# A graph-attention and routed-attention layer on one core: an undivided run of products in each group, wider small products and filling products at the start, another order in the drain

## The chip, the cores and the metric

The kernel runs on one core of a Trainium2 chip. The metric is device time in microseconds, the median of several executions. TensorE's products (PE in the profile) are started with a weight load (PEld) and a stream of columns; VectorE is DVE, ScalarE is ACT, GpSimd is POOL, and SP starts the large transfers.

## The reference, cut to what matters

128 graphs of 64 nodes with 384 features (8192 rows) go through three steps. First a graph attention over each graph's 64 nodes, masked by its adjacency matrix; then an attention in which only the 10 least-scored of 64 rows get their attention output, while the others get a mixed row; then a two-layer network of width 1536.

```python
x = x + gnn(layernorm(x), adj, adj, ...)          # W1..W4, 384x384
normed = ln(layernorm(x), g1, b1)                  # routed attention
scores = sigmoid(normed @ Wr + br); idx = top_k(-scores, 10)
attn_out = softmax(q k' / sqrt(32)) v @ Wo         # 12 heads
mix_out  = (normed + scores * pooled) @ Wm + bm
h = normed_in + where(picked, attn_out, mix_out)
x = x + h + gelu(ln(h, g2, b2) @ W1 + bf1) @ W2 + bf2
```

## The kernel before, in words

The rows are worked in G = 16 groups of 512 (8 graphs; T = 4 tiles of 128 rows). Every engine has an order of its own, written out by hand, and semaphores tie the five orders together. Nothing is planned by a program: what stands later on an engine waits for what stands before it.

**The attention part.** `over_groups` calls on each engine `opening`, then `both(a, b, nxt, far)` 14 times (12 of them in a loop), then `drain(a, b)`. In one call of `both`, the second half of the graph attention of group `a`, the whole routed attention of group `b` = a - 1 and the first half of the graph attention of `nxt` = a + 1 are woven into one another; `far` = a + 2 is loaded and normalised. The long products of 32-bit numbers are done as `split`: each operand is a high and a low part, and three products of them are added up for each of the C = 3 chunks of 128 features, 9 products in all. `queries_t(nxt)` is three such splits, 27 products of 512 columns (the matrix is `wa`, the rows are `xt`). It writes three of the eight banks of the accumulator memory. In the kernel before, TensorE does the first split (9 products, bank 5) between `pooled_rows(b)` and `picked_queries(b)`, and the other two (18 products, banks 2 and 3) after `attn_logits(b)`; ScalarE takes them with `t_take`, divided in the same way.

TensorE's order in one call of `both` is, from the middle on: `gather(b)` (L1561), `pooled_rows(b)` (L1569), the first split of `queries_t`, `picked_queries(b)` (L1580), `x1_rows(a)` (L1518), `attn_logits(b)` (L1594), the other two splits, `prob_t(b)` (L1601), `twice_mapped(nxt)`, `probable_rows(b)` (L1621), `att(nxt)` (L1475), `contexts(b)` (L1632), `once_mapped(nxt, 0)`, `context_rows(b)` (L1649), `once_mapped(nxt, 1)`, `scatter(b)` (L1657); the next call begins with `once_mapped(a, 2)`, `nht(b)` (L1531), `once_mapped(a, 3)` and `mixed(b)`. A split has line L1420 whichever step asks for it.

VectorE's order in the same call has `xt_lo(nxt)` (L1002), `queries(b)` (L1165, it takes what `picked_queries` made and frees `attn_logits`), `x1_take(a)` (L1067, it frees the banks of `x1_rows`), `logits(b)` and `probabilities(b)`. Near its end stand `att_logits(nxt)`, `hid_rows(a)` (L1100, four rows of tiles from `x1` to `hid`, wanted by `unrouted` in the next call), `row_take(b)` (L1190, it frees `scatter(b)`), `x_rows(far)` and `merge(b)`.

**The opening** folds the weight matrices: products of them with one another (L1791, L1809), transposes (L1781, L1447), and `by_feature` (L1774), which multiplies a matrix by a single column of biases, in 9 products of one column each. It begins with 18 products of ones (L1787) that use no data. A 32-bit product shows as two records.

**The drain** does the last two groups and prepares the network part: it splits that part's weights and turns its first rows. There `probable_rows` writes six results through three banks, and each bank must be read by ScalarE (`u_rows_take`) before it is written again.

**The network part** (`mlp_*`) follows, with `up` (L319) and `down` (L465). The change doesn't touch it.

Of the kernel before, what the change touches and what calls it, by code (L numbers as in the profile page):

```python
# [26 lines left out]
P = 128  # L27
# [5 lines left out]
T = 4  # L33
# [41 lines left out]
def program(nc, x, adj, gW1, gb1, gW2, gb2, gW3, gb3, gW4, gb4, g1, b1, g2, b2, Wr, br, Wq, bq, Wk, bk,  # L75
# [12 lines left out]
    with ExitStack() as ctx:  # L88
# [90 lines left out]
        with ExitStack() as stage:  # L179
            gnn_raw = {n: sb(f"raw_{n}", [P, C, D], F32, stage) for n in ("w1", "w2", "w3", "w4")}  # L180
            w4t = sb("w4t", [P, C, D], F32, stage)
            b2_bc, b3_bc = (sb(n, [P, C, P], F32, stage) for n in ("b2_bc", "b3_bc"))
            gnn_rows = sb("gnn_rows", [2, D], F32, stage)
# [301 lines left out]
        with ExitStack() as c1:  # L485
# [28 lines left out]
            U_APART, T_APART = (4, 5, 7, 1, 2, 3), (5, 2, 3)  # L514
# [7 lines left out]
            final = home({i: bank[i - 4] for i in range(4, 8)}, nh_last, y_last, k_last)  # L522
# [19 lines left out]
            with nc.Block() as block:  # L542
# [113 lines left out]
                def _(act):  # L656
# [12 lines left out]
                    def t_take(g, ms, banks=T_BANK):  # L669
                        for m in ms:  # L670
                            act.wait_ge(q["t_mm"], g * 3 + m + 1)
                            nc.scalar.activation(t_f[:, m, :], bank[banks[m]][:, :], ACT.Identity,
# [98 lines left out]
                    def both(a, b, nxt, far):  # L771
# [24 lines left out]
                        if nxt is not None:  # L796
# [21 lines left out]
                    def drain(a, b):  # L818
# [10 lines left out]
                        k_take(b, (1,))  # L829
                        w1_high(act, 0)  # L830
                        sel_take(b)
                        k_take(b, (2,))
                        st_take(b, usual, True)
                        nht_hi(a, final)
                        w1_high(act, 1)
                        exp_logits(b)
                        w1_high(act, 2)
                        wm_take(a, (0, 1), final)
                        wm_take(a, (2,), final)
                        pt_take(b)  # L840
                        wm_take(a, (3,), final)
                        z_exp(a, final)
# [19 lines left out]
                        for c in range(C):  # L862
                            u_rows_take(a, c, final)
# [59 lines left out]
                def _(dve):  # L923
# [275 lines left out]
                    def both(a, b, nxt, far):  # L1199
# [10 lines left out]
                        if b is not None:  # L1210
                            queries(b)
# [23 lines left out]
                        if a is not None:  # L1235
                            hid_rows(a)
# [7 lines left out]
                    def drain(a, b):  # L1244
# [28 lines left out]
                        unrouted(a, final)  # L1273
# [4 lines left out]
                        probabilities(a, final)  # L1278
                        for m in range(W2_AHEAD):
# [6 lines left out]
                    def gnn_rows_spread():  # L1286
# [3 lines left out]
                        for c in range(C):  # L1290
                            for bc_, v in ((b2_bc, "gb2"), (b3_bc, "gb3")):
# [25 lines left out]
                    def shared_column():  # L1317

                        dve.wait_ge(q["u_mm"], 1)
                        nc.vector.tensor_copy(W43T[0][:, :, D], bank[6][:, 0:C]).then_inc(q["u_step"], 1)  # L1320
                        dve.wait_ge(q["u_step"], 1)
                        nc.vector.tensor_tensor(W43T[1][:, :, D], bank[6][:, 0:C], W43T[0][:, :, D], ALU.subtract).then_inc(q["u_step"], 1)
# [33 lines left out]
                    def opening():  # L1356
# [10 lines left out]
                        nc.vector.tensor_copy(cT[:, :], v[:, 0:C]).then_inc(q["c_taken"], 1)  # L1367
                        nc.vector.tensor_copy(beta[:, :], v[:, 4:5]).then_inc(q["c_taken"], 1)
# [34 lines left out]
                        hid_rows(0)  # L1403
# [6 lines left out]
                def _(pe):  # L1410
# [39 lines left out]
                    def queries_t(g, ms, banks=T_BANK):  # L1450

                        for m in ms:
                            if m == 0 and banks is T_APART:
                                pe.wait_ge(q["k_taken"], g * 3 - 3)
                            if m == (1 if banks is T_APART else 0):
                                pe.wait_ge(q["x1_taken"], g * T)
                            if m == 0:
# [439 lines left out]
```

## Time and profile before

| | us |
|---|---|
| median of 3 runs (lowest, highest) | 1742.08 (1739.15, 1746.46) |
| the profiled execution's own time | 1742.45 |
| its span, first to last instruction | 1740.6 |
| PE busy | 1723.5 (99%) |
| DVE busy | 1124.8 (65%) |
| ACT busy | 641.6 (37%) |
| mean granted TensorE clock | 0.997 |

The span is what the trace covers; the execution's own time has 1.85 us around it. Busy time of PE counts the modelled time of products that overlap, so that a short wait between two products can stand inside it. The distance between the starts of two runs of products tells more.

### The profile page before, as it was taken

Reading aid. Unit: us, or ns where it says so; the run is one execution under the profiler, and the core shown is the slowest. Engines: PE = TensorE matmul, PEld = TensorE weight load, DVE = VectorE, ACT = ScalarE, POOL = GpSimd, SP = SyncE. Lnnn points to the kernel's source line nnn. Section 1 sums busy time; section 2 is a strip of 40 time slices with the busy share of each in tenths; the row PEclk is TensorE's granted clock in tenths of the full one; section 3 lists DMA queues with packets and bytes.
Section 4 is the critical chain, followed back from the end, with each engine's and each line's share of the span. In section 5 each row is a group of like instructions: output and inputs, shape, how many; then the busy total and the mean of one; then the engine's idle time right before and its main releaser. Section 6 shows DMA issues by size and latency. Waiting matters only on the chain.

```text
span 1740.6 us, 38198 instructions
## 1 busy us (share of the span) xinstructions
PE 1723.5 (99%) x15337; PEld 1497.5 (86%) x15337; DVE 1124.8 (65%) x2743; ACT 641.6 (37%) x1255; POOL 91.0 (5%) x68
## 2 busy tenths in 40 slices
PE   9999999999999999999999999999999999999999
PEld 7788888888888888888768999999999999999998
DVE  5787888778888788887775544544444544544443
ACT  3554544545544455444452222222222222222221
POOL 2000000000000000000000000000000000000000
PEclk9999999999999999999999999999999999999999
DMA  6111111101111111111411111011111011111100
GB/s 177 40 39 38 42 57 39 57 36 39 57 57 39 38 37 57 57 39 38 147 56 55 55 56 55 19 36 54 54 54 54 27 41 41 54 54 54 55 19 18
DMA packets 66844, 88.92 MB, mean 51 GB/s; under 512 B 12066, under 2 KB 66340, under 8 KB 66788
## 3 DMA queue, kind: packets, MB, share of 16 engines
q1 hardware_dynamic: 64880, 87.63, 14.9%
q8 instruction: 41, 0.67, 0.2%
q0 software_dynamic: 560, 0.29, 0.1%
q10 hardware_dynamic: 1348, 0.21, 0.1%
q14 instruction: 15, 0.12, 0.0%
HBM read 50.37 MB, written 37.75 MB: 51 GB/s over the span
## 4 chain that ended last, share of the span: by engine, by line
PE 86%; DVE 10%; DMA 2%; issue 2%; ACT 1%; DVEq 0%; POOL 0%; SPq 0%
PE bank L319 23%; PE bank L465 23%; PE bank L1420 22%; PE bank L1518 2%; DMA x_in<-in_x 2%; PE bank L1594 2%; DVE stats L952 1%; PE bank L1621 1%; PE bank L1447 1%; PE bank L307 1%; PE bank L1531 1%; PE bank L1580 1%; DVE y_last L1028 1%; PE bank L1657 1%; PE bank L1561 1%
## 5 line engine op out<-in xcount | busy, mean ns | idle before, releaser
L465 PE MATMUL bank<-w2s,hid 128*128 128x384 f32 x2304 | 437.1, 338 | 1.2 <-DVE hid L334 1.2
L465 PEld LDWEIGHTS bank<-w2s,hid 128*128 128x128 f32 x2304 | 404.4, 188 | 14.9 <-DVE hid L334 2.0
L395 ACT ACTIVATE kT<-bank,hb 128x512 f32<-128x512 f32 x192 | 132.1, 688 | 629.3 <-PE bank L319 622.9
L332 DVE CAST hid<-kT 128x512 fp32r<-128x512 f32 x192 | 82.0, 427 | 416.8 <-ACT kT L395 412.0
L319 PE MATMUL bank<-nht,w1s 128*128 128x512 f32 x864 | 216.8, 395 | 1.2 <-DVE nht L298 1.2
L319 PEld LDWEIGHTS bank<-nht,w1s 128*128 128x128 f32 x864 | 160.5, 188 | 32.2 <-DVE nht L298 1.8
L319 PE MATMUL bank<-wk,w1s 128*128 128x512 f32 x576 | 149.6, 395 | 0.0
L334 DVE TENSOR_TENSOR hid<-kT,hid 128x512 fp32r<-128x512 f32 x192 | 132.9, 692 | 6.6
L319 PEld LDWEIGHTS bank<-wk,w1s 128*128 128x128 f32 x576 | 106.6, 187 | 17.5
L1420 PE MATMUL bank<-w3t,xt 128*128 128x384 f32 x576 | 119.3, 352 | 0.0
L1420 PEld LDWEIGHTS bank<-w3t,xt 128*128 128x128 f32 x576 | 99.3, 188 | 13.1 <-issue 7.6
L1420 PE MATMUL bank<-nht,wk 128*128 128x512 f32 x432 | 107.8, 399 | 0.0
L1420 PE MATMUL bank<-xt,wa 128*128 128x512 f32 x432 | 107.4, 400 | 0.0
L1420 PE MATMUL bank<-w43t,xt 128*128 128x386 f32 x576 | 105.5, 341 | 0.0
L1420 PE MATMUL bank<-wmr,nht 128*128 128x386 f32 x576 | 104.9, 339 | 0.0
L1420 PEld LDWEIGHTS bank<-wmr,nht 128*128 128x128 f32 x576 | 101.8, 188 | 0.3
L1420 PEld LDWEIGHTS bank<-xt,wa 128*128 128x128 f32 x432 | 78.8, 188 | 26.8 <-DVE xt L1002 7.5
L1420 PEld LDWEIGHTS bank<-w43t,xt 128*128 128x128 f32 x576 | 101.1, 189 | 0.2
L1420 PEld LDWEIGHTS bank<-nht,wk 128*128 128x128 f32 x432 | 79.6, 188 | 17.3 <-issue 0.6
L319 PE MATMUL bank<-wmr,w1s 128*128 128x512 f32 x288 | 82.8, 396 | 0.0
L632 POOL TENSOR_TENSOR small<-small,singles 128x8 f32<-128x8 f32 x16 | 46.8, 2924 | 670.3 <-DVE small L1082 670.3
L1165 DVE TENSOR_TENSOR q_blk<-bank,cols 32x240 f32<-32x240 f32 x64 | 25.8, 404 | 61.9 <-PE bank L1580 61.2
(286 smaller groups left out, 2346.3 us busy)
## 6 DMA issues: line engine op xcount, KB each, us to landing
x_in<-in_x SPq DMA_DIRECT2D x16, 768.0 KB, 4.6
x_scratch<-x SPq DMA_DIRECT2D x16, 768.0 KB, 3.6
x<-x_scratch SPq DMA_DIRECT2D x16, 768.0 KB, 6.2
h_scratch<-y_sb SPq DMA_DIRECT2D x15, 768.0 KB, 3.6
hid<-h_scratch SPq DMA_DIRECT2D x15, 768.0 KB, 4.6
out<-y_sb SPq DMA_DIRECT2D x15, 768.0 KB, 3.6
w_raw<-in_L_ffn_W SPq DMA_DIRECT2D x3, 768.0 KB, 8.9
w_raw<-in_L_ffn_W SPq DMA_DIRECT2D x4, 576.0 KB, 12.3
```

The source lines that it names most:

```text
L307: mm = nc.tensor.transpose(bank[TB[c]][:, t * P:(t + 1) * P], n2[:, t, c * P:(c + 1) * P], ident)
L319: mm = nc.tensor.matmul(bank[4 + m % 2][:, :], W1S[a][:, c, m * P:(m + 1) * P], NT2B[odd][b][c], start=(c == 0 and i == 0), stop=(c == C - ...
L332: nc.vector.tensor_copy(HID[0][:, m % R3, :], hid_f[:, m % R3, :]).then_inc(mlp["h_hi"], 1)
L334: nc.vector.tensor_tensor(HID[1][:, m % R3, :], hid_f[:, m % R3, :], HID[0][:, m % R3, :], ALU.subtract)\
L395: nc.scalar.activation(hid_f[:, m % R3, :], bank[4 + m % 2][:, :], ACT.Gelu, bias=hb[:, m:m + 1]).then_inc(mlp["gelu_done"], 1)
L465: mm = nc.tensor.matmul(bank[t][:, 0:D], HID[a][:, k % R3, ts], W2S[b][:, k, :], start=(k == 0 and i == 0), stop=(k == FC - 1 and i == 2))
L632: nc.gpsimd.tensor_tensor(small[:, X1_RSTD:X1_RSTD + 2, :], small[:, X1_VAR:X1_VAR + 2, :], mhalf[:, :].unsqueeze(1).to_broadcast([P, 2, T ...
L952: ins = nc.vector.bn_stats(stats[:, t, :], src[:, t, 0:D])
L1165: ins = nc.vector.tensor_tensor(own, qp[r, :, :, :], bqT[r, :].unsqueeze(1).unsqueeze(3).to_broadcast([DH, GB, C, K]), ALU.add)
L1420: mm = nc.tensor.matmul(out, lhs[a][c], rhs[b][c], start=(c == 0 and i == 0), stop=(c == C - 1 and i == 2))
L1518: mm = nc.tensor.matmul(bank[X1_BANK[t]][parts(i), 0:D], TNF[:, t, i * L:(i + 1) * L], SV[:, t, i, :], start=True, stop=True)
L1594: mm = nc.tensor.matmul(w.bank[LG_BANK][f * S:f * S + HQ * K, b * L:(b + 1) * L], q_blk[:, b, of:of + HQ * K], w.kT[:, at:at + L], start=( ...
```

## The change

It does four things.

1. In `both`, `queries_t(nxt)` is one run of three splits after `attn_logits(b)`, in banks 1, 2 and 3. `t_take` follows it in one piece, after `exp_logits(b)`. `attn_logits` no longer waits for the first `t_take`.
2. `hid_rows` leaves the end of the call: `hid_rows(b)` stands ahead of `queries(b)` in the next one, and `x1_take` waits for it. In the last call (`far` is None) `hid_rows(a)` is also done at the end as before. `hid_rows(0)` leaves the opening.
3. In the opening, both `by_feature` calls use a vector of biases spread over 128 columns, so each product has 128 columns instead of one; VectorE spreads one vector more. Three products of ones stand ahead of the wait for `vec_taken`, six ahead of `fn_t(0)`.
4. In the drain, TensorE does `keys(b, 2)` ahead of `x1_rows(a)`, `picked_queries(b)` ahead of `scatter_t(b)`, `attn_logits(b)` ahead of `nht(a)`, and `mixed(a)` in one piece. VectorE does `queries(b)` ahead of `both_scales(a)`, `logits(b)` ahead of `lows(a)`, `probabilities(b)` ahead of `w1_low(0)`, and `unrouted(a)` after `probabilities(a)`. ScalarE's order follows. The last group's `probable_rows` uses five banks.

```diff
 # ScalarE and TensorE, both()
-                            t_take(nxt, (0,), T_APART)
                             exp_logits(b)
-                            t_take(nxt, (1, 2), T_APART)
+                            t_take(nxt, range(C))
...
-                            queries_t(nxt, (0,), T_APART)
                             picked_queries(b)
                             x1_rows(a, nxt is not None)
-                            attn_logits(b, nxt=nxt)
+                            attn_logits(b)
-                            queries_t(nxt, (1, 2), T_APART)
+                            queries_t(nxt, range(C))
 # VectorE, x1_take() and both()
                         dve.wait_ge(q["x1_stored"], g * 16)
+                        dve.wait_ge(q["hid_ready"], g)
...
+                            hid_rows(b)
                             queries(b)
...
-                        if a is not None:
+                        if far is None:
                             hid_rows(a)
 # VectorE, drain()
+                        queries(b)
                         both_scales(a)
                         nh_rows(a, final)
-                        queries(b)
+                        logits(b)
                         lows(NHT_BANK, NHT, "nht_hi", "nht_lo", a, range(C), final)
-                        logits(b)
+                        probabilities(b)
                         w1_low(dve, 0)
-                        probabilities(b)
...
                         queries(a, final)
-                        unrouted(a, final)
                         for c in range(2):
                             turned_low(dve, 0, 0, c)
                         logits(a, final)
                         turned_low(dve, 0, 0, 2)
                         probabilities(a, final)
+                        unrouted(a, final)
 # TensorE, drain()
                         nf(a)
+                        keys(b, (2,))
                         x1_rows(a, False)
                         gather(b)
                         pooled_rows(b)
-                        keys(b, (2,))
+                        picked_queries(b)
                         scatter_t(b, usual, True)
-                        picked_queries(b)
+                        attn_logits(b)
                         nht(a, final)
-                        attn_logits(b)
-                        mixed(a, (0, 1, 2), final)
+                        mixed(a, range(T), final)
                         prob_t(b)
-                        mixed(a, (3,), final)
 # TensorE, the opening
-                                mm = nc.tensor.matmul(into[:, at + m:at + m + 1], lhsT[:, c, tile(m)], rhs[:, c:c + 1],
+                                mm = nc.tensor.matmul(into[:, tile(m)], lhsT[:, c, tile(m)], rhs[:, c, :],
...
+                    def busy(n, into):
+                        for i in range(n):
+                            nc.tensor.matmul(into[:, 0:P], ones, ones, start=True, stop=True)
...
+                        busy(3, bank[5])
                         pe.wait_ge(q["vec_taken"], 1)
...
                         xt(1, cs=(0, 1))
+                        busy(6, bank[6])
                         fn_t(0)
 # the banks of the last group's probable_rows
-            U_APART, T_APART = (4, 5, 7, 1, 2, 3), (5, 2, 3)
+            U_APART, U_FINAL = (4, 5, 7, 1, 2, 3), (4, 5, 7, 8, 9, 4)
+            final = home({**{i: bank[i - 4] for i in range(4, 8)}, 8: bank[6], 9: bank[7]}, nh_last, y_last, k_last)
```

## Rows read from the trace of the kernel before

**Rows 1.** Window of the 14 calls of both: length; busy (count) by engine; clock, DMA share, GB/s.

```profile
90.00:838.00 748.00, 746.56 (x9563) 633.75 (x9562) 611.29 (x1670) 372.59 (x813) 56.83 (x27) 1.00 0.13 45
```

**Rows 2.** Timeline, PE, one group: start us, duration us, group [idle before <-releaser].

```profile
323.80 2.35 PE L1420 MATMUL bank<-xt,wa 128*128 128x512 f32 x9
326.07 1.45 PE L1580 MATMUL bank<-selT,wq 128*32 128x80 f32 x72
330.18 1.99 PE L1594 MATMUL bank<-kT,q_blk 128*30 128x64 f32 x96
332.10 4.41 PE L1420 MATMUL bank<-xt,wa 128*128 128x512 f32 x18
336.34 0.60 PE L1601 MATMUL bank<-cst,kT 128*128 128x128 f32 x4
...
352.49 2.02 PE L1420 MATMUL bank<-w3t,xt 128*128 128x384 f32 x9
354.76 0.93 PE L1657 MATMUL bank<-kT,scatT 32*128 32x384 f32 x8 [0.25 <-DVE kT L1190]
355.62 1.86 PE L1420 MATMUL bank<-w3t,xt 128*128 128x384 f32 x9
357.31 1.47 PE L1531 MATMUL bank<-cst,nh 128*128 128x128 f32 x12
```

**Rows 3.** Timeline of the same group, DVE and ACT.

```profile
321.32 1.89 DVE L1002 TENSOR_TENSOR xt<-xt_f,xt 128x512 fp32r<-128x512 f32 x3
323.25 0.36 ACT L742 COPY selT<-bank 128x240 f32<-128x240 f32 x1 [0.20 <-PE bank L1561]
327.59 1.66 DVE L1165 TENSOR_TENSOR q_blk<-bank,cols 32x240 f32<-32x240 f32 x4 [4.38 <-PE bank L1580]
329.28 1.95 DVE L1067 TENSOR_TENSOR x<-bank,y_last 128x384 f32<-128x384 f32 x4
...
352.59 1.65 DVE L1100 TENSOR_SCALAR hid<-x,mvh,small 128x384 f32<-128x384 f32 x4
354.15 0.55 DVE L1190 TENSOR_TENSOR kT<-bank,r_bias 128x384 f32<-128x384 f32 x1
```

**Rows 4.** Waits of PEld from 90 to 838 us: total, times, longest.

```profile
PEld bank L1657 <- DVE kT L1190: 5.5, 13, 0.8
```

**Rows 5.** Windows of the opening in which the granted clock was 0.50.

```profile
19.85:23.26 3.41, 3.41 (x7) 1.88 (x7) 2.11 (x10) 0.00 (x0) 1.04 (x1) 0.50 1.06 381
60.81:67.63 6.82, 6.82 (x39) 4.76 (x40) 3.11 (x16) 4.55 (x11) 0.00 (x0) 0.50 0.00 0
```

**Rows 6.** Timeline, PE, the opening up to 28 us.

```profile
6.66 1.39 PE L1787 MATMUL bank<-kT 128*128 128x128 f32 x11
7.88 5.97 PE L1791 MATMUL bank<-raw_w 128*128 128x384 f32 x18
17.81 2.07 PE L1774 MATMUL bank<-cols,raw_w 128*128 128x1 f32 x18
19.74 7.74 PE L1809 MATMUL bank<-w4t,raw_w 128*128 128x384 f32 x18
```

**Rows 7.** Timeline, PE and DVE, the opening from 59 to 72 us.

```profile
59.54 0.66 PE L1493 MATMUL bank<-cst,FN 128*128 128x128 f32 x4 [1.32 <-DVE FN L1058]
64.83 0.16 DVE L1327 TENSOR_TENSOR wmr<-cols 128x3 fp32r<-128x3 f32 x1 [3.64 <-PE bank L1851]
69.02 1.94 DVE L1067 TENSOR_TENSOR x<-bank,y_last 128x384 f32<-128x384 f32 x4
71.02 3.26 PE L1420 MATMUL bank<-xt,wa 128*128 128x512 f32 x13
```

**Rows 8.** Timeline, PE, the drain up to 869 us.

```profile
863.52 2.37 PE L1531 MATMUL bank<-cst,SV 128*128 128x128 f32 x12 [1.01 <-DVE SV L1095]
866.35 1.99 PE L1594 MATMUL bank<-kT,q_blk 128*30 128x64 f32 x96 [0.46 <-DVE q_blk L1165]
```

**Rows 9.** Timeline, PE, the drain from 902 to 910 us.

```profile
902.88 0.66 PE L1601 MATMUL bank<-cst,SV 128*128 128x128 f32 x4 [0.79 <-DVE SV L1184]
907.37 1.16 PE L1621 MATMUL bank<-pT,SV 64*128 64x120 f32 x16 [0.66 <-ACT U L764]
```

More of the change, by code:

```diff
@@ L181, in program @@
             w4t = sb("w4t", [P, C, D], F32, stage)
-            b2_bc, b3_bc = (sb(n, [P, C, P], F32, stage) for n in ("b2_bc", "b3_bc"))
+            gb1_bc, b2_bc, b3_bc = (sb(n, [P, C, P], F32, stage) for n in ("gb1_bc", "b2_bc", "b3_bc"))
             gnn_rows = sb("gnn_rows", [2, D], F32, stage)
@@ L667, in xt_take, with t_take @@
                         nc.scalar.copy(XT[0][:, :, GT:GT + L], XT[0][:, :, 0:L]).then_inc(q["xt_wrap"], 1)
-                    def t_take(g, ms, banks=T_BANK):
+                    def t_take(g, ms):
                         for m in ms:
                             act.wait_ge(q["t_mm"], g * 3 + m + 1)
-                            nc.scalar.activation(t_f[:, m, :], bank[banks[m]][:, :], ACT.Identity,
+                            nc.scalar.activation(t_f[:, m, :], bank[T_BANK[m]][:, :], ACT.Identity,
                                                  bias=cT[:, m:m + 1]).then_inc(q["t_taken"], 1)
@@ L1448, in xt, with queries_t @@
                             mm.then_inc(q["xt_mm"], 1)
-                    def queries_t(g, ms, banks=T_BANK):
+                    def queries_t(g, ms):
                         for m in ms:
-                            if m == 0 and banks is T_APART:
-                                pe.wait_ge(q["k_taken"], g * 3 - 3)
-                            if m == (1 if banks is T_APART else 0):
+                            if m == 0:
                                 pe.wait_ge(q["x1_taken"], g * T)
-                            if m == 0:
                                 pe.wait_ge(q["xt_taken"], g * 3 + 3)
-                            split(bank[banks[m]][:, :], cut(WA, tile(m)), cut(XT, every), "xt_lo" if m == 0 else None, g).then_inc(q["t_mm"], 1)
+                            split(bank[T_BANK[m]][:, :], cut(WA, tile(m)), cut(XT, every), "xt_lo" if m == 0 else None, g).then_inc(q["t_mm"], 1)
                     def twice_mapped(g, ts):
@@ L1583, in picked_queries, with attn_logits @@
                         mm.then_inc(q["q_mm"], 1)
-                    def attn_logits(g, w=usual, nxt=None):
-                        if nxt is not None:
-                            pe.wait_ge(q["t_taken"], nxt * 3 + 1)
+                    def attn_logits(g, w=usual):
                         pe.wait_ge(q["k_taken"], g * 3 + 3)
@@ L1604, in probable_rows @@
                     def probable_rows(g, c, w=usual, nxt=None):
-                        banks = U_BANK if nxt is None else U_APART
+                        banks = U_FINAL if w is final else U_BANK if nxt is None else U_APART
                         if c == 0:
                             pe.wait_ge(q["lg_taken"], g + 1)
-                        if c == 1 and nxt is None:
+                        if c == 1 and nxt is None and w is usual:
                             pe.wait_ge(q["u_rows_taken"], g * 6 + 1)
@@ L1785, in opening @@
                         pe.wait_ge(q["ones_set"], 2)
-                        for i in range(18):
-                            nc.tensor.matmul(bank[7][:, 0:P], ones, ones, start=True, stop=True)
+                        busy(18, bank[7])
                         for c in range(C):
@@ L1798, in opening @@
                         pe.wait_ge(q["spread_made"], 1)
-                        by_feature(0, gnn_raw["w1"], col["gb2"], bank[6]).then_inc(q["u_mm"], 1)
+                        by_feature(gnn_raw["w1"], b2_bc, bank[6]).then_inc(q["u_mm"], 1)
                         pe.wait_ge(q["w4_loaded"], 16)
@@ L1802, in opening @@
                         turned("w4", 0).then_inc(q["w4_mm"], 1)
-                        by_feature(0, gnn_raw["w2"], col["gb1"])
+                        by_feature(gnn_raw["w2"], gb1_bc)
                         pe.wait_ge(q["w3_lo"], C)
```

33 lines of the change are left out of this document (14 added, 19 removed).

## The prediction

> **What bounds the kernel now.** I read the busy time by stages first. From 90 to 838 us, the 14 calls of `both`, PE is busy for 746.56 of 748.00 us, DVE for 611.29, ACT for 372.59 [rows 1]; the network part behind it is untouched. So TensorE sets the pace, and only two things can help: fewer waits inside its stream, or products that run faster. Busy time hides short waits, so I then read the starts of PE's runs in one group. There the reader is to see the same shape twice. Nine products of `once_mapped` with a free road take 357.31 - 355.62 = 1.69 us; the nine ahead of `scatter` take 354.76 - 352.49 = 2.27 us, and the releaser is DVE L1190, `row_take` [rows 2]. That is a wait of 0.58 us. The waits of PEld show it in 13 calls, 5.5 us together [rows 4]. Then I read the clock: it stood at 0.50, that is 1.2 instead of 2.4 GHz, in two stretches of the opening, 3.41 and 6.82 us long [rows 5]. Last, the drain, where PE has gaps of 0.5 to 1.0 us [rows 8, 9].
>
> **hid_rows moved.** `row_take` stands behind `hid_rows(a)`, 352.59 + 1.65 = 354.24 [rows 3]; its own row starts at 354.15 and takes 0.55, and `scatter` starts at 354.76 [rows 2, 3]. Without `hid_rows` it can start as soon as `context_rows` has landed, about 352.8, and ends at 353.4. PE is through its nine products at 352.49 + 1.69 = 354.18. So the wait goes with 0.8 us to spare, and nothing is late next: `scatter` then waits for PE itself. Per call the gain lies between the PEld wait, 5.5/13 = 0.42, and the 0.58 of this call; I take 0.46. It holds in 13 of the 14 calls (in the last `hid_rows(a)` stays): 6.0 us, bounds 5.2 and 7.5.
>
> Its new place must be paid by slack. DVE ends `xt_lo` at 321.32 + 1.89 = 323.21; `hid_rows(b)` then ends at 324.86 [rows 3]. `queries` started 327.59 - 326.07 = 1.52 us after `picked_queries` [rows 2, 3]; that one now starts at 323.80, in the place of the first split, so `queries` can't start before 325.32. `hid_rows` fits with 0.46 us to spare. In the old place of it DVE now reaches `x_rows` and `merge` earlier. The new wait for `hid_ready` is met by DVE's own order; queued behind it are `x1_take` and all that follows, which come after `hid_rows` anyway. SP's store of `x1` and load of `far` follow `x1_take` and `x_and_bias`, which come about 2 us earlier; no transfer is added.
>
> **One divided run.** The first split took 326.07 - 323.80 = 2.27 us, the other two 4.41 us less the overlap of about 0.17, 4.24. Each run pays for its first and last product: 4.24/18 is 0.236 per product, 2.27/9 is 0.252. Undivided, 27 x 0.236 = 6.36, a gain of 0.15; by the difference of the two runs, 1.97 for nine, it is 0.30. I take 0.2, nearer to the first, times 14: 2.7 us (2.1 to 4.2).
>
> The split also covered ScalarE's copy `selT`, which `picked_queries` waits for. It ends at 323.25 + 0.36 = 323.61 [rows 3], and PE arrives at 323.80: hidden, by 0.19 us only. Then `queries` runs 325.32 to 326.98, `x1_take` (1.95) to 328.93. PE ends `x1_rows` 323.80 + 4.11 = 327.91 (330.18 - 326.07 for the two steps), `attn_logits` 1.92 later, 329.83 [rows 2]. So `attn_logits` finds `queries` done with 0.9 us to spare, and the undivided run finds `x1_take` done, which it waits for now as a whole, also with 0.9. `probabilities` gets more cover than before, 27 products in place of 18. The later `t_take(0)` is wanted by the second tile of `twice_mapped` only, over 5 us on.
>
> **The opening, first stretch.** One column costs as much as 128: `by_feature` takes (19.74 - 17.81)/18 = 0.107 us per record, the ones with 128 columns (7.88 - 6.66)/11 = 0.111 [rows 6]. So 36 wider records cost 0.1 us in all; at the half clock they would cost 0.1 us more each, 3.8 us at most. Three more spreads on DVE are hidden: it stands idle behind them until ScalarE has the first folded matrix. What they may bring: ahead of the fall at 19.85 us PE had done little but one-column products. The 18 products behind them took 7.74 us, the same shape at full clock 5.97 [rows 6]: 1.8 us, if the clock holds. I take 1.7. All engines then follow PE, so it is passed on.
>
> By the Trainium skill's page "TensorE: Matmul & The Clock Gate", section "Back-to-back issue gap", matmuls of 1 to 64 columns come every 60 cycles and those of 128 every 134, so widening would cost some 31 ns a record, 1.1 us as an estimate. The rows show no such difference for these 32-bit products, and the sum goes by the rows.
>
> **The opening, second stretch.** The nine products of ones in the two waits are 18 records, 18 x 0.111 = 2.0 us, of which the last 12 (1.3 us) stand in the wait of 1.32 us ahead of `fn_t(0)` [rows 7]. They cost nothing if PE waits anyway, and at most 2.0. If the clock holds from 60.81 to 67.63, work of 6.82 us takes half of it, 3.4 us less [rows 5]. But DVE bounds the gain: it waits 3.64 us until 64.83 for the product L1851, then works without a gap until the end of `x1_take`, 69.02 + 1.94 = 70.96, and the next splits start at 71.02 [rows 7]. Only what comes before 64.83, about 3.9 us at half clock of which some is a wait for DVE and ScalarE, shortens that chain: I take 1.7 us, bounds 0 and 2.0. PE would idle 1.5 us ahead of those splits, which may cost it the clock again.
>
> **The drain.** `keys(b, 2)` now fills the wait for `nf_take` ahead of `x1_rows(a)`, but `x1_rows(a)` starts 1.3 us later for it, and `x1_take`, statistics, `nh_rows` and `nht(a)` with it. `attn_logits(b)` waits for `queries(b)`, which DVE does behind the statistics, and PE idles there as long as it idled ahead of `nht(a)` and `attn_logits(b)` before (1.01 and 0.46 us of full idle [rows 8]). I make it even, -1 to +1. Then two clear gains: with `unrouted(a)`, four operations, behind `probabilities(a)`, the wait of 0.79 us ahead of `prob_t(a)` goes [rows 9]; I take 0.8. With five banks the second third of `probable_rows(a)` waits for nothing, the third only for a copy made early: two waits, each 0.66 us of full idle and 0.9 us between starts [rows 9], go: 1.8 us. `unrouted(a)` itself lands where DVE idles while PE does `probable_rows`; without that idle time it would push `split_hidden`. Together 2.6 us (1 to 4).
>
> **Sum.** 6.0 + 2.7 + 1.7 + 1.7 + 2.6 = 14.7 us. 1742.45 - 14.7 = 1727.7 us. The profiled execution is 0.4 us over the median of the runs shown, 1742.08, so nothing has to be shifted.
>
> **Rivals.**
> 1. *The clock falls anyway in the opening*, because PE still waits there (1.5 us more ahead of 71). For: the stretches at 0.50 stood where PE was far from idle, so a little filling may not decide it. Then 3.4 us are missing: 1731.1. Chance 0.20.
> 2. *The cover of the first split is missed.* `picked_queries` has 0.19 us of slack on ScalarE's queue, in which the last `k_take`, `nf_take` and `selT` stand. If ScalarE comes 0.5 us late, 0.3 to 0.5 us go in each of 14 calls, up to 7: 1734.7. Against: ACT idled 0.20 us ahead of it. Chance 0.12.
> 3. *Slower: hid_rows lands on the path.* `hid_rows(b)` has 0.46 us ahead of `queries`, and `queries` 0.9 us ahead of `attn_logits`. If `xt_lo` ended 1.4 us later than in the row, each further us would be paid 14 times; all of the 1.65 us is 23.1: 1727.7 + 23.1 = 1750.8. It decides from a delay of 1.4 us; against it, DVE follows PE at a fixed distance in each call. Chance 0.04.
> 4. *The steady gain isn't there*: another wait stands behind `row_take` at the same place (`scatT`, the bank), 6 us missing: 1733.7. Chance 0.06.
>
> The forecast itself has 0.58. About 0.5% (8.7 us, the limit 1733.4) is what a measurement of this kernel can tell from no change. Faster by more than that: the forecast, rival 1 and part of 4, 0.81. Within: rival 2, the rest of 4 and mixtures, 0.15. Slower: 0.04. The range goes from the upper bounds (steady 10, opening 5, drain 4: 1723) to rival 2, 1736.
>
> **What would show it.** Right: the nine products ahead of `scatter` take 1.7 us; no wait on L1190 but in the last call; a period of about 52.8 instead of 53.4 us; one run of 27 products of 6.3 us; `picked_queries` straight behind `pooled_rows`; no stretch at 0.50 after the first 7 us; three runs of `probable_rows` without a gap in the drain. Wrong: a new PEld wait on `selT`, `q_blk` or `x` in each group, or a stretch at 0.50 between 15 and 70 us.

## The result and the profile after

The changed kernel took 1734.67 us, the median of ten runs (1732.65 to 1735.36); the kernel before, on the same chip and in turn with it, 1742.6. The ratio is 0.9952, with a 95% interval from 0.9943 to 0.9962: some 8 us faster, with 14.7 expected. The profiled execution took 1734.45 us, with a span of 1732.2.

The busy line of the page (share of the span, instructions) and three stretches of the trace (length; busy and count of PE, PEld, DVE, ACT, POOL; clock, DMA share, GB/s):

```profile
PE 1716.3 (99%) x15355; PEld 1498.5 (87%) x15355; DVE 1128.8 (65%) x2746; ACT 641.7 (37%) x1255; POOL 91.1 (5%) x68
```

```profile
57.40:71.00 13.60, 12.23 (x73) 7.88 (x72) 11.41 (x39) 5.82 (x12) 1.01 (x1) 1.00 0.16 58
90.00:826.00 736.00, 735.33 (x9516) 629.04 (x9516) 610.17 (x1663) 367.53 (x803) 56.99 (x27) 1.00 0.14 45
854.48:857.90 3.42, 3.05 (x90) 3.08 (x92) 2.04 (x6) 0.00 (x0) 0.39 (x1) 0.50 0.00 0
```

The shares tell nothing; PE is as full as it was [rows 1]. What is to be seen is the clock: no stretch at 0.50 in the opening any more once the clock has risen, where there were two [rows 5], but a new one in the drain, from 854.5 us.

For the ledger I took the start of each `scatter` run in both traces:

| stretch | before | after | change | predicted |
|---|---|---|---|---|
| start to 1st scatter | 140.94 | 136.52 | -4.4 | -3.4 and the first call's -0.7 |
| 2nd call | 53.37 | 53.90 | +0.5 | -0.7 |
| the 12 calls after it, each | 53.45 | 53.02 | -0.43, -5.2 together | -0.66, in the last -0.2: -7.5 together |
| 14th to 15th, first half of the drain | 55.31 | 57.73 | +2.4 | 0 |
| 15th to 16th, its second half | 27.85 | 26.14 | -1.7 | -2.6 |
| the rest | 821.68 | 821.69 | 0.0 | 0 |
| span | 1740.6 | 1732.2 | -8.4 | -14.7 |

About half of what is missing is in the drain, the rest in the calls. Timeline of PE in one group of the changed kernel, answering [rows 2]:

```profile
292.82 2.10 PE L1642 MATMUL bank<-wo,ctxT 128*128 128x384 f32 x6
294.46 2.05 PE L1418 MATMUL bank<-w3t,xt 128*128 128x384 f32 x9
296.44 0.93 PE L1650 MATMUL bank<-kT,scatT 32*128 32x384 f32 x8
...
319.02 1.45 PE L1575 MATMUL bank<-selT,wq 128*32 128x80 f32 x72
...
323.13 1.99 PE L1587 MATMUL bank<-kT,q_blk 128*30 128x64 f32 x96
325.05 6.48 PE L1418 MATMUL bank<-xt,wa 128*128 128x512 f32 x27
331.37 0.60 PE L1594 MATMUL bank<-cst,kT 128*128 128x128 f32 x4
```

DVE and ACT in the same group, answering [rows 3]:

```profile
294.96 0.56 DVE L1187 TENSOR_TENSOR kT<-bank,r_bias 128x384 f32<-128x384 f32 x1 [1.80 <-PE bank L1642]
...
316.60 1.90 DVE L998 TENSOR_TENSOR xt<-xt_f,xt 128x512 fp32r<-128x512 f32 x3
318.41 1.65 DVE L1097 TENSOR_SCALAR hid<-x,mvh,small 128x384 f32<-128x384 f32 x4
318.51 0.36 ACT L742 COPY selT<-bank 128x240 f32<-128x240 f32 x1 [0.19 <-PE bank L1556]
320.53 1.66 DVE L1162 TENSOR_TENSOR q_blk<-bank,cols 32x240 f32<-32x240 f32 x4 [0.47 <-PE bank L1575]
322.22 1.95 DVE L1064 TENSOR_TENSOR x<-bank,y_last 128x384 f32<-128x384 f32 x4
```

The undivided run takes 331.37 - 325.05 = 6.32 us. `row_take` (L1187) now waits 1.80 us for its product and ends at 295.52, 0.9 us ahead of `scatter`. Yet the nine products ahead of `scatter` take 296.44 - 294.46 = 1.98 us, not the 1.69 of the step: the wait has gone and most of the time is still there.

PE in the drain, answering [rows 8, 9]:

```profile
854.85 3.41 PE L1587 MATMUL bank<-kT,q_blk 128*30 128x64 f32 x96 [2.24 <-DVE q_blk L1162]
...
860.39 6.76 PE L1418 MATMUL bank<-wmr,nht 128*128 128x386 f32 x36 [0.66 <-DVE nht L991]
866.99 0.60 PE L1594 MATMUL bank<-cst,kT 128*128 128x128 f32 x4
868.62 1.16 PE L1614 MATMUL bank<-pT,nh 64*128 64x120 f32 x16 [1.03 <-ACT pT L751]
...
888.22 1.09 PE L307 MATMUL bank<-cst,v_sb 128*128 128x128 f32 x8 [1.26 <-DVE y_sb L1193]
...
894.57 0.96 PE L319 MATMUL bank<-nht,w1s 128*128 128x512 f32 x3 [0.58 <-DVE nht L298]
896.32 0.66 PE L1594 MATMUL bank<-cst,SV 128*128 128x128 f32 x4 [0.79 <-DVE SV L1181]
...
899.00 2.97 PE L1614 MATMUL bank<-pT,SV 64*128 64x120 f32 x48
901.90 2.37 PE L319 MATMUL bank<-nht,w1s 128*128 128x512 f32 x9
```

In the first half stand a wait of 2.24 us for `q_blk`, behind it the same 96 products in 3.41 instead of 1.99 us [rows 8], at the half clock, and a wait of 1.03 us for `pT` that was not there before. In the second half the three thirds of `probable_rows` have become one run of 2.90 us.

### The profile page after: what moved, and what is told of

Its sections match the earlier page's. It is cut to its first block, busy times and chain, and to the rows that moved or that the text cites. A ratio compares the mean times of both kernels' runs of the same rounds, so it can differ in the third digit from the quotient of the medians.

```text
span 1732.2 us, 38236 instructions
## 1 busy us (share of the span) xinstructions
PE 1716.3 (99%) x15355; PEld 1498.5 (87%) x15355; DVE 1128.8 (65%) x2746; ACT 641.7 (37%) x1255; POOL 91.1 (5%) x68
## 4 chain that ended last, share of the span: by engine, by line
PE 98%; DVE 2%; ACT 0%; issue 0%; DVEq 0%; ACTq 0%
PE bank L1418 30%; PE bank L319 23%; PE bank L465 23%; PE bank L1614 3%; PE bank L1513 2%; PE bank L1642 2%; PE bank L1587 2%; PE bank L1470 1%; PE bank L1625 1%; PE bank L1445 1%; PE bank L307 1%; PE bank L1526 1%; PE bank L1575 1%; PE bank L1650 1%; PE bank L1556 1%; PE bank L1564 1%
## 5 line engine op out<-in xcount | busy, mean ns | idle before, releaser
L319 PE MATMUL bank<-nht,w1s 128*128 128x512 f32 x864 | 216.8, 395 | 0.6 <-DVE nht L298 0.6
L319 PEld LDWEIGHTS bank<-nht,w1s 128*128 128x128 f32 x864 | 160.4, 188 | 31.5 <-DVE nht L298 1.0
L319 PE MATMUL bank<-wk,w1s 128*128 128x512 f32 x576 | 149.5, 394 | 0.0
L319 PEld LDWEIGHTS bank<-wk,w1s 128*128 128x128 f32 x576 | 106.6, 187 | 17.5
L1418 PE MATMUL bank<-xt,wa 128*128 128x512 f32 x432 | 103.5, 396 | 1.4 <-DVE x L1064 1.4
L319 PE MATMUL bank<-wmr,w1s 128*128 128x512 f32 x288 | 82.8, 396 | 0.0
L319 PEld LDWEIGHTS bank<-wmr,w1s 128*128 128x128 f32 x288 | 54.0, 187 | 13.1
```

The lines of the kernel that those rows point to most:

```text
L319: mm = nc.tensor.matmul(bank[4 + m % 2][:, :], W1S[a][:, c, m * P:(m + 1) * P], NT2B[odd][b][c], start=(c == 0 and i == 0), stop=(c == C - ...
L1418: mm = nc.tensor.matmul(out, lhs[a][c], rhs[b][c], start=(c == 0 and i == 0), stop=(c == C - 1 and i == 2))
```

## The experiments

All times are medians, each ratio is to the kernel before in the same batch (1743.82, 1744.58 or 1743.84 us). In the counts of a timeline each f32 product has two records: three products of ones are x6.

### One part at a time

`opening_only`, `groups_only` and `drain_only` each make one part of the change, the hunks of the diff that belong to it, and leave the others.

> The kernel before with the changed opening alone (wide columns, products of ones in two waits). My theory, from the two traces: the opening gives most of the gain, 4.4 us up to the first scatter (140.94 against 136.52 us), of which 0.7 may be an earlier rise of the clock at the start: 1738.5, between 1737 and 1739.5. The rival, that groups and drain help one another and the opening alone gives what my prediction said, 3.4 us: 1739.2. No stretch at 0.50 after the first 7 us and the first scatter near 136.5 us by both; by the rival that the clock falls where it likes, a stretch at 0.50 comes back in some execution and the gain is under 3 us.

> The kernel before with the changes in the 14 calls of both alone (undivided run, hid_rows moved). My theory: the period falls from 53.42 to 53.02 us, 0.4 in each of some 13 calls, 5.2 us, less a single wait of 0.7 us in the second call if it comes again: 1742.6 - 4.6 = 1738.0. The rival, my prediction's own sum of 8.7 us, which the whole change may have hidden behind something in the drain: 1733.9.

> The kernel before with the changed drain alone. My theory: the drain as a whole loses 0.7 us, for it loses 2.4 in its first half (the wait for the queries, the clock that falls in it, the wait for pT behind the undivided mixed) and gains 1.7 in its second: 1743.3. If the clock's fall there is only this trace's chance and the rest stands: 1741.9. The prediction's term, a gain of 2.6: 1740.0.

| | us | ratio (95%) |
|---|---|---|
| opening_only | 1739.90 | 0.9978 (0.9969 to 0.9986) |
| groups_only | 1737.61 | 0.9964 (0.9951 to 0.9978) |
| drain_only | 1743.24 | 0.9994 (0.9985 to 1.0004) |

By the medians the opening is worth 3.9 us, the groups 6.2, the drain 0.6: 10.7 us by parts, where the whole gave 7.9. The medians of 8 to 12 executions can't tell whether that gap is real: the interval of `groups_only` alone goes from 3.8 to 8.5 us. The traces close it. The opening gains 140.94 - 136.73 = 4.2 us up to the first scatter in `opening_only`; the groups gain 0.2 there and 694.81 - 690.37 = 4.4 us from the first scatter to the 14th in `groups_only`; the drain loses 3.0 and gains 2.5 in `drain_only`. Together that is 8.3 us, and the whole has 8.4. Only the two halves of the drain differ in the whole, -2.4 and +1.7 where they are -3.0 and +2.5 alone. The period of a call is 53.45 in `opening_only`, 53.46 in `drain_only`, 53.01 in `groups_only`: nothing but the groups' part touches it. `drain_only` has both halves apart: 58.31 us for the first, 3.0 more than before, and 25.33 for the second, 2.5 less.

The timeline of PE in the second call of `groups_only` shows where that call loses its gain:

```profile
163.30 0.92 PE L1576 MATMUL bank<-selT,wq 128*32 128x80 f32 x41
165.23 0.76 PE L1576 MATMUL bank<-selT,wq 128*32 128x80 f32 x31 [1.01 <-issue]
```

PE stops for 1.01 us inside `picked_queries`, with no semaphore as releaser. In the changed kernel the same stop is 0.67 us, up to 160.39. No other call has it. It stands in the second call of all six kernels that have the undivided run (0.52 to 1.01 us) and in none of the eight others.

### The groups: which of the two edits, and what the wait was

`hid_only` moves `hid_rows` alone; the divided run stays.

```diff
+                        dve.wait_ge(q["hid_ready"], g)      # x1_take
...
+                            hid_rows(b)
                             queries(b)
...
-                        if a is not None:
+                        if far is None:
                             hid_rows(a)
...
-                        hid_rows(0)
```

> The kernel before with hid_rows moved alone; the first split stays between pooled_rows and picked_queries. My theory: the wait ahead of scatter was 0.14 to 0.2 us a call, so the period falls from 53.45 to about 53.27 us and 2.3 us are gained in all: 1741.5. The prediction's term: 0.46 a call, 6.0 us: 1737.5. On the single wait in the second call: my theory is that TensorE's instructions are fetched there for the first time and that the split gave the fetch time, so with the split in its place the second call takes no longer than the third; the rival, that it comes from hid_rows, would show a second call longer by 0.9 us here too.

1740.77 us, ratio 0.9979 (0.997 to 0.9988). Its period is 53.26 us. So `hid_rows` is worth 0.19 us per call, and the undivided run the other 0.25. (The median gained 3.1 us, the periods 2.5; 4 of its 11 executions had a mean clock of 0.999 and took 1738.1 us, more often than the kernel before, as a table below shows.) PE in this kernel, the nine products ahead of `scatter` in one group, and its second call:

```profile
161.51 2.34 PE L1421 MATMUL bank<-xt,wa 128*128 128x512 f32 x9
163.78 1.45 PE L1581 MATMUL bank<-selT,wq 128*32 128x80 f32 x72
...
349.97 2.02 PE L1421 MATMUL bank<-w3t,xt 128*128 128x384 f32 x9
351.92 0.93 PE L1658 MATMUL bank<-kT,scatT 32*128 32x384 f32 x8
```

351.92 - 349.97 = 1.95 us with nothing to wait for. And with the first split still ahead of `picked_queries`, its 72 products come in one piece: the second call takes 53.25 us, as the others do.

`scatter_fill` puts three unused products of 128 columns into the wait of the kernel before. If the wait is real, they are free.

```diff
+                            for i in range(3):
+                                nc.tensor.matmul(bank[7][:, 0:P], same, same, start=True, stop=True)
                             scatter(b)
```

> The kernel before with three products of a constant matrix (6 records, 0.67 us) ahead of scatter in each of the 14 calls, their result overwritten. It measures how long scatter really waited for row_take there. My theory from the trace after, where the nine products ahead of scatter take 1.95 us with nothing to wait for: the true wait is 0.14 us a call, so each call grows by 0.67 - 0.14 = 0.53, 7.4 us in all: 1750. The prediction's reading, a wait of 0.46: each call grows by 0.21, 2.9 us in all: 1745.5.

1750.42 us, ratio 1.0034 (1.0022 to 1.0046). PE in one group (L1717 is the line of the three new products):

```profile
303.34 0.83 PE L1717 MATMUL bank<-cst 128*128 128x128 f32 x6
304.10 0.93 PE L1657 MATMUL bank<-kT,scatT 32*128 32x384 f32 x8
```

Six records at 0.111 us [rows 6] are 0.67 us of work, and the period grows by 53.92 - 53.45 = 0.47. So 0.20 us of them were covered. (In this run `scatter` starts 2.62 us after its nine products in each call, the 1.95 of `hid_only` and 0.67.) Two ways, the same answer: the wait ahead of `scatter` was 0.2 us in the mean, where I had 0.46.

### The opening: wider products or products of ones

`open_wide` keeps the widened `by_feature` and leaves out both fills. `open_fill` has the fills and leaves `by_feature` at one column.

```diff
 # open_fill, on the kernel before
+                        for i in range(3):
+                            nc.tensor.matmul(bank[5][:, 0:P], ones, ones, start=True, stop=True)
                         pe.wait_ge(q["vec_taken"], 1)
...
+                        for i in range(6):
+                            nc.tensor.matmul(bank[6][:, 0:P], ones, ones, start=True, stop=True)
                         fn_t(0)
```

> The kernel before with the wide columns alone in the opening, without the products of ones in the waits. My theory: the one-column products bring the first fall of the clock and the waits at 55 and 58 us with the thin products behind them the second, so the first goes and the second stays, the first scatter comes at 138.8 us, 2 us are gained: 1741.8. The rival: the wide columns alone remove both, first scatter at 136.7 and 4 us gained: 1739.8.

> The kernel before with the products of ones alone in the two waits of the opening; the one-column products stay. My theory: the first fall stays, the second goes, first scatter at 139.0 us, 1.9 us gained: 1741.9. The rival: the second stays too, for its one-column products (L1850), and nothing is gained: 1743.7.

`open_wide`: 1740.08 us, ratio 0.9981 (0.9972 to 0.999). `open_fill`: 1743.40 us, ratio 0.9997 (0.9988 to 1.0006). The windows of the first, in which no stretch at 0.50 is left:

```profile
7.00:20.00 13.00, 13.00 (x84) 10.45 (x83) 6.69 (x23) 3.64 (x9) 5.16 (x9) 1.00 1.08 297
20.00:70.00 50.00, 46.40 (x296) 34.56 (x295) 36.14 (x105) 25.52 (x56) 2.35 (x2) 1.00 0.19 64
```

and of the second, where the stretch that began at 19.85 us [rows 5] begins at 17.2 and lasts 10.3 us, while the one from 60.8 us is gone:

```profile
17.20:27.50 10.30, 10.30 (x35) 8.18 (x36) 5.59 (x21) 1.24 (x3) 1.04 (x1) 0.50 0.76 269
27.50:72.00 44.50, 43.78 (x296) 33.43 (x294) 30.37 (x84) 25.62 (x56) 1.31 (x1) 1.00 0.08 22
```

By the medians the widening does the whole work: `open_wide` gains 3.8 us, the widening with the fills 3.9, the fills alone 0.4 with an interval that includes zero. I had given the second stretch to the fills, and that fell.

The granted clock of all fourteen traces says more of the two stretches. All seven kernels with one-column `by_feature` have the first: the clock falls between 17.2 and 19.9 us. None of the seven with 128 columns has it. The second, from 60.7 us or later, is in five of the first seven (not in `hid_only` and `open_fill`) and in one of the others (`after_best`). So the first stretch is shown to come with the one-column products. How products that end by 20 us could decide the second isn't shown.

Each stretch costs time in some executions and not in others. The mean granted clock of every timed execution shows it:

| | executions by mean clock, with their mean time |
|---|---|
| before | 22 at 0.994 to 0.997 (13 at 0.996: 1743.9); 3 at 0.999: 1741.1; 2 at 1.000: 1739.7 |
| hid_only | 7 at 0.996: 1741.2; 4 at 0.999: 1738.1 |
| open_fill | 6 at 0.997: 1744.5; 4 at 0.999: 1741.7; 1 at 1.000: 1739.6 |
| opening_only | 6 at 0.999: 1740.6; 6 at 1.000: 1739.6 |
| open_wide | 3 at 0.998: 1740.8; 2 at 0.999: 1741.1; 6 at 1.000: 1739.7 |

The kernel before reaches 1739.7 us by itself, in 2 of 27 executions. The widened opening brings no faster one; it makes half of them like those two, and the others 1.0 to 1.4 us slower in the mean. The mean clock doesn't tell where a stretch lies: in the trace of `opening_only`, at 0.999, it is not in the opening but in the drain, from 898.74 to 902.16 us, and the second half of that drain takes 29.42 us instead of 27.85.

### The drain

`drain_end_only` has of the drain only the five banks and `unrouted(a)` behind `probabilities(a)`.

```diff
+            U_FINAL = (4, 5, 7, 8, 9, 4)
-                        unrouted(a, final)
                         for c in range(2):
                             turned_low(dve, 0, 0, c)
                         logits(a, final)
                         turned_low(dve, 0, 0, 2)
                         probabilities(a, final)
+                        unrouted(a, final)
```

> The kernel before with the last part of the drain alone (unrouted(a) behind probabilities(a), five banks for the last probable_rows). My theory: 1.7 to 2.5 us are gained, 1.8 by the banks and up to 0.7 by unrouted: 1740.5. The rival, that the network part takes the gain back (it waits for its hidden values early on): 1742.6.

1739.95 us, ratio 0.998 (0.9968 to 0.9992). First half 55.30 us, as before; second 25.33, 2.5 less. The timeline of PE has both gains, and also the wait of 0.79 us that I had said would go:

```profile
901.69 0.96 PE L319 MATMUL bank<-nht,w1s 128*128 128x512 f32 x3 [0.59 <-DVE nht L298]
903.44 0.66 PE L1602 MATMUL bank<-cst,SV 128*128 128x128 f32 x4 [0.79 <-DVE SV L1185]
...
906.11 2.98 PE L1622 MATMUL bank<-pT,SV 64*128 64x120 f32 x48
```

From `scatter(b)` to `prob_t(a)` it takes 903.44 - 892.32 = 11.12 us, before 902.88 - 891.05 = 11.83: 0.7 gained, but in the waits of L319 for `turned_low`, which `unrouted` had held up.

Three kernels mend the first half of the changed drain. `after_fill` puts ten unused products ahead of `attn_logits(b)`, `after_prob` divides `mixed(a)` again, `after_keys` is `after_prob` with `keys(b, 2)` behind `picked_queries(b)`.

```diff
 # after_fill, on the changed kernel
-                        attn_logits(b)
+                        attn_logits(b, fill=10)    # 10 products same x same into its own bank, ahead of the wait for q_taken
 # after_prob, on the changed kernel (ScalarE's order follows)
-                        mixed(a, range(T), final)
+                        mixed(a, (0, 1, 2), final)
                         prob_t(b)
+                        mixed(a, (3,), final)
```

> The changed kernel with 10 products of a constant matrix, their result unused, in the drain ahead of attn_logits(b), where TensorE waited 2.2 us for the queries and the clock then fell (854.5 to 857.9 us). My theory: the wait itself brings the fall, so the clock holds, attn_logits takes 1.92 instead of 3.34 us, and 1.4 us are gained: 1733.2. The rival: the products stand in the way of the queries' wait or the fall comes a window later for the waits ahead of nht and mixed, then nothing is gained, 1734.7 or some tenths more.

> The changed kernel with prob_t(b) and ScalarE's copy pT put back in between the third and the fourth part of mixed(a). My theory: the undivided mixed took the cover of that copy, for which TensorE waited 1.0 us (866.99 to 868.62); now the wait is 0 and 1.2 us are gained: 1733.5. The rival: the following keys(a) and spread(a) wait for wm_take and the scores instead, which come later, and the gain is under 0.4 us: 1734.4.

> The changed kernel with prob_t(b) back in between the parts of mixed(a) and with keys(b, 2) behind picked_queries(b), in the place of the wait for the queries. My theory: x1_rows(a) starts 1.3 us earlier, DVE then is bound by picks(b) and gains 0.9, the wait of 2.2 us ahead of attn_logits is filled with 2.2 us of keys, a wait of 0.9 us for TNF comes back ahead of x1_rows; the clock holds; together with pT the 15th scatter comes 3 us earlier: 1731.7. The rival: DVE is the bound from 855 us on and gives back all but its own 0.9: 1733.8.

| | us | ratio (95%) | first half | second half |
|---|---|---|---|---|
| changed kernel | 1734.67 | 0.9952 | 57.73 | 26.14 |
| after_fill | 1732.98 | 0.993 (0.9912 to 0.9947) | 56.24 | 25.33 |
| after_prob | 1733.59 | 0.9936 (0.9918 to 0.9954) | 55.19 | 25.31 |
| after_keys | 1733.38 | 0.9935 (0.9917 to 0.9952) | 55.88 | 26.35 |

The three ratios lie within each other's intervals, each from four executions, so the stretches of the trace have to tell them apart. The fill gives 1.5 us in the first half: the time up to `attn_logits` is as long, but the products behind it run at full clock. In `after_prob`'s profiled execution the wait of 2.24 us is there without any fill and the clock holds:

```profile
855.70 1.99 PE L1588 MATMUL bank<-kT,q_blk 128*30 128x64 f32 x96 [2.24 <-DVE q_blk L1163]
```

So its 55.19 has both effects, 1.0 for `pT` and 1.5 for the clock, the second by chance. All the executions speak for the fill being more than that: the mean clock was 1.000 in four of four of `after_fill`, but in one of ten of the changed kernel and in one of four of `after_prob`. `after_keys` moves the wait only. PE in its drain:

```profile
851.11 0.62 PE L1576 MATMUL bank<-selT,wq 128*32 128x80 f32 x23 [0.63 <-issue]
...
854.81 1.98 PE L1588 MATMUL bank<-kT,q_blk 128*30 128x64 f32 x94 [0.67 <-ACT kT L737]
857.17 0.27 PE L1588 MATMUL bank<-kT,q_blk 128*30 128x64 f32 x2 [0.38 <-issue]
```

`after_best` has `after_prob` and `after_fill` together.

> The changed kernel with both repairs of the drain: prob_t(b) back between the parts of mixed(a), and 10 unused products ahead of attn_logits(b). My theory: the two gains don't meet in one place, 1.2 for pT and 1.4 for the clock where it falls: 1732.1, and less spread between executions. The rival: the changed kernel with prob_t(b) put back already held its clock in the traced execution (1731.97), so the products bring nothing more to the median: 1733.4.

1731.84 us, ratio 0.9933 (0.9919 to 0.9947), the fastest of all: some 3 us under the changed kernel. First half 55.12, second 25.31. Against the 55.31 of the kernel before, the new order in the first half is worth 0.2 us once both losses are mended; nearly all that the drain gives is in its second half. Its drain:

```profile
853.95 2.40 PE L1584 MATMUL bank<-cst 128*128 128x128 f32 x20
856.28 1.99 PE L1590 MATMUL bank<-kT,q_blk 128*30 128x64 f32 x96
...
865.38 0.60 PE L1597 MATMUL bank<-cst,kT 128*128 128x128 f32 x4
865.74 1.84 PE L1419 MATMUL bank<-wmr,nht 128*128 128x386 f32 x9
867.51 1.16 PE L1617 MATMUL bank<-pT,nh 64*128 64x120 f32 x16
```

The ten products fill the wait for `q_blk`, and the last nine products of `mixed` cover ScalarE's copy of `pT`.

## Why the prediction was right or wrong

The direction held, and so did the two mechanisms in the groups, one of them at less than half its size; the time, 1734.67, lies 7 us above the forecast and inside the range. One term was mis-sized by more than half, and one cost, that of the drain's first half, was missed. The gain of 7.9 us also lies within the 8.7 that the prediction called indistinguishable from no change, an outcome to which it gave 0.15. The interval of the ratio, 0.9943 to 0.9962, shows that ten executions tell far smaller changes than that. That rival 2 names the very time, 1734.7, is luck: nothing of what it says came about.

| term | predicted | measured | from |
|---|---|---|---|
| hid_rows moved | 6.0 (5.2 to 7.5) | 0.19 x 13 = 2.5 | hid_only |
| one undivided run | 2.7 (2.1 to 4.2) | 0.25 x 14 = 3.5, less 0.7 for the one stop | groups_only, hid_only |
| opening | 3.4 | 3.9 in the median; 4.0 in the two traces, the 4.4 less the first call's 0.4 | opening_only, the ledger |
| drain, first half | 0 (-1 to 1) | -2.4 | the ledger |
| drain, second half | 2.6 | 1.7, by itself 2.5 | the ledger, drain_end_only |

**hid_rows.** The failed step is the reference for a run without a wait. I took the nine products behind `scatter`, 1.69 us, but those ahead of it follow a run of six records of f32 products of 384 columns, and their row starts while the last of those still works: 294.46, against 292.82 + 2.10 = 294.92. Behind `scatter` the overlap is 0.07 us [rows 2]. That this is why the two places differ is my reading; that they differ is measured. Without any wait this place takes 1.95 us, at most 1.98, in the changed kernel and in `hid_only` alike. Against 1.95 the 14 runs of before are 0.00 to 0.58 over, 2.3 us together. The second support of the term, the PEld wait of 0.42 per call [rows 4], has the same flaw. PEld waits of the changed kernel, from 90 to 830 us:

```profile
PEld bank L1650 <- issue: 3.5, 14, 0.3
```

0.25 us of it is there with nobody to wait for; 0.42 - 0.25 is 0.17, close to the measured 0.19. The group that I had chosen for [rows 2] took 2.27, so its wait was 0.32 us and not 0.58; it was also the second longest of the 14, behind one of 2.53. Rival 4 saw a part of this (the gain isn't there), but for another cause.

**The slack.** It came out as worked out. `hid_rows` fits, and DVE idles 0.47 us ahead of `queries` (0.46 computed). `selT` ends at 318.87 and `picked_queries` starts at 319.02: 0.15 us of cover (0.19 computed). `x1_take` ends at 324.17, the undivided run starts at 325.05, 0.9 later. So rivals 2 and 3 fell.

**One undivided run.** It takes 6.32 us, where the two runs' 2.27 + 4.24 less the 0.2 that I took make 6.31; by the periods a call gained 0.25. (14 times 0.2 is 2.8, not the 2.7 of the sum; and the 10 us of the range for the steady part is less than its terms' own 7.5 + 4.2. Neither slip changes the outcome.) It also had a cost that the prediction didn't name: the stop in the second call. PE's timeline there, in the changed kernel:

```profile
159.10 0.62 PE L1575 MATMUL bank<-selT,wq 128*32 128x80 f32 x23
160.39 1.06 PE L1575 MATMUL bank<-selT,wq 128*32 128x80 f32 x49 [0.67 <-issue]
```

**The opening.** Together the two terms came out in size, the second for a wrong reason: its 1.7 us were to come from the products of ones, and `open_wide`, without any, has its first scatter at 137.65 us, 3.3 earlier than before. Rival 1, that the clock falls anyway, fell for the changed kernel's traces; it isn't excluded for each execution, since the one profiled of `after_best`, with the same opening, was at 0.50 from 62.2 to 65.6 us. Of the gain in the two traces some 0.7 us are chance: the clock rose at 4.6 instead of 6.2 us. The 36 wider records cost what was expected. PE in the changed opening, where `by_feature` is L1764:

```profile
17.03 2.17 PE L1764 MATMUL bank<-gb_bc,raw_w 128*128 128x128 f32 x18
19.04 5.97 PE L1802 MATMUL bank<-w4t,raw_w 128*128 128x384 f32 x18
...
66.83 3.49 PE L1418 MATMUL bank<-xt,wa 128*128 128x512 f32 x14 [1.37 <-DVE x L1064]
```

19.04 - 17.03 = 2.01 us, with one column 19.74 - 17.81 = 1.93 [rows 6]: about 0.1 us for these 18, and the other 18 took the same 2.13 in both traces. The products behind take 5.97 us again. And DVE does bound the second stretch: PE idles 1.37 us for `x` ahead of 66.83 (1.5 computed). The spacing that the Trainium skill's page "TensorE: Matmul & The Clock Gate" gives in the section "Back-to-back issue gap" would have made it 1.1 us, by the prediction's estimate from its figures. For these 32-bit products the traces don't agree: 0.1 us.

**The drain.** "I make it even" was the missed step. I set the new idle time for `q_blk` equal to the old waits, 1.01 and 0.46 us; it became 2.24, and in it PE's clock fell, for 1.4 us more. And in one piece `mixed(a)` gave up what covered `prob_t`'s copy on ScalarE, 1.03 us: I had looked for cover in the groups, where `probabilities` got more of it, and not asked the same of `prob_t` here. In the second half the five banks gave 4.71 - 2.90 = 1.81 us, as computed. The 4.71 are from these rows of the kernel before:

```profile
905.56 1.16 PE L1621 MATMUL bank<-pT,SV 64*128 64x120 f32 x16
...
910.27 2.36 PE L319 MATMUL bank<-nht,w1s 128*128 128x512 f32 x9
```

`unrouted` gave 0.7 of 0.8, in another wait than said. The changed kernel gives 0.8 of it back in the wait for `merge` (1.26 us, 0.45 before), because DVE waits 1.44 us for the load of `nh` from `h_scratch`:

```profile
880.84 1.94 DVE L237 BATCH_NORM_STATS2 stats<-nh 128x6 f32<-128x384 f32 x4 [1.44 <-DMA nh<-h_scratch]
```

In `after_keys` DVE's wait is 1.65 us and the second half 26.35; in `after_fill` and `after_prob` it is 0.49 and 0.61, in `after_best` and `drain_only` there is none, and the half takes 25.3 in all four. So the 0.8 us is the late load's. From its issue to its landing the load takes 5.80 us in the changed kernel and 6.01 in `after_keys`, 4.85 and 4.98 in `after_fill` and `after_prob`, and 4.5 in `after_best`, `drain_only` and the kernel before; why stays open.

## What to carry to other kernels

Measure a wait against the same place without it, not against the same shape elsewhere: fill it with unused products and see how much of them is free. Ask of every run that is joined or moved what its pieces covered: here a copy on ScalarE, and perhaps instructions still being loaded. And where a clock stretch comes and goes with the execution, look at the mean clock of all runs before giving a change the credit.

## What the runs showed of the hardware

- PE can stop inside a stretch of short products with no semaphore to wait for, perhaps for the loading of its instructions. In the second call, the first pass through the loop's instructions, it stopped 0.67 us (1.01 in `groups_only`) behind 96 records of `gather`, 8 of `pooled_rows` and 23 of `picked_queries`, which had all begun within 2.2 us. In the changed kernel the queue named instruction moves packets then and none from 190 to 780 us. DMA queues of the changed kernel from 128 to 190 us (packets, MB, share):

```profile
q8 instruction: 7, 0.11, 0.7%
```

  With nine products of 512 columns between the two (`hid_only`) there is no stop. In the drain, which runs once, `drain_only` stopped for 0.98 us and `after_keys` for 0.63 in the same run of short products, where it stands right behind `pooled_rows`; the four other kernels with that order, the changed one among them, did not stop there. Nor did the six kernels with the undivided run stop in the first call or the last, which stand outside the loop, have the same order and are passed once. So a first pass isn't enough for a stop. That it is the loading is concluded from this, not tried by itself, and entering the loop stands as a rival for the stop in the second call. The Trainium skill's page "Runtime: NRT & Kernel Launch", section "Instruction fetch mechanics", has the fetch hidden by the rate at which instructions are issued; if the stop is the loading, it wasn't hidden here.
- The clock fell in a wait of 2.24 us, between stretches in which PE was full, and in the profiled execution of `after_prob`, with the same wait, it held. It also fell behind shorter ones: 1.59 us in `drain_only`, soon after the stop of 0.98 us, and waits of 0.99 and 0.79 us, 0.96 us of work between them, in `opening_only`. With ten products in the wait it held there in both traces that had them, and in all four executions of `after_fill` the mean clock was 1.000.
- PE was busy throughout with the one-column records and the transposes between them (4.74 of 4.80 us from 13.0 to 17.8 us in the kernel before), and yet its clock fell behind them in seven of seven traces; with 128 columns in none of seven. Of the executions of the kernel before, 2 of 27 had a mean clock of 1.000; with 128 columns, 6 of 12 (`opening_only`) and 6 of 11 (`open_wide`).
